# Expert stages with the up and down products of neighbouring blocks interleaved

## The chip, the cores and the metric

The kernel runs on one core of a Trainium2 chip. The metric is the device time of one execution in microseconds, taken as the median of several runs.

## The reference, cut to what matters

Two layers work on 16 x 100 tokens of width 256. Each layer is a cross attention and a mixture of experts. The change touches only the two expert computations:

```python
# layer 0: 16 experts, capacity 250 tokens each, hidden width 512
xs = flat[idx]                                   # tokens gathered for this expert
y = (silu(xs @ w1) * (xs @ w3)) @ w2             # then weighted and added back
# layer 1: 8 experts, hidden width 1024, top 2 of 8
y = gelu(flat @ w1[e].T + b1[e]) @ w2[e].T + b2[e]
```

In layer 1 the kernel computes only the routed tokens, packed into 20 blocks of 256 rows; each block belongs to one expert, whose matrices are fetched for it.

## The kernel before, in words

The program is a row of phases, each with its own semaphores and a barrier behind it: attention, routing, shared experts, `invert` (which tokens go where), `experts_phase`, `combine_phase`, and the same again for layer 1. `experts_phase` (L1678) is the one that changes; it runs once for layer 0 (16 blocks of 250 rows, `FC` = 4 chunks of 128 hidden columns) and once for layer 1 (20 blocks of 256 rows, `FC` = 8 chunks).

Every fp32 operand of a product is split into a high part (rounded to fp32r) and a low part (the rest), and `three_products` (L443) adds high x high, high x low and low x high in PSUM. So the work of a block n is:

- **GpSimd** gathers the token rows into `xs` by indirect DMA (`rows_of`, L1776), two issues a block. It copies the row numbers into a small `which` tile first (L1766). In layer 1 it also issues the indirect loads of the expert's matrices (L1806) and biases (L1813).
- **TensorE** transposes `xs` into `psX` (`turn`, L1824: four transposes).
- **ScalarE** rounds it to `xsT_high` (L1861), and rounds each raw weight matrix to its high part (L1866). **VectorE** makes the low parts: `xsT_low` (L1898) and the weights' (L1902). In layer 0 the low part of the third (down) matrix is made by GpSimd (L1784).
- **TensorE** runs the up products, `FC` chunks, into `ps1` (and `ps3` in layer 0), two buffers each. In layer 0 ScalarE applies silu (L1876), VectorE multiplies (L1908), ScalarE rounds (L1879) and VectorE subtracts (L1915). In layer 1 ScalarE applies gelu (L1883), and VectorE rounds (L1913) and subtracts (L1915). The result is `hid`, high and low, of which there is one buffer.
- **TensorE** runs the down products over all chunks of `hid` for two halves of the rows into `psY`, and VectorE takes `psY` to `ys` (L1922, L1924), which SyncE's queue stores (L1748).

The order on every engine is written out: `step` does all of block n, and at its end prepares block n+1 (`split`). TensorE does all up chunks of block n, the transposes of block n+1, and all down products of block n. ScalarE does the nonlinear part of block n, then x and all weight matrices of block n+1; VectorE does likewise and then takes y. The raw weights have one buffer, the split weights two. Loops run over pairs of blocks (`Fori`); the last pair is written out. A phase starts with `ph.credit()`, a block of its own in which SyncE raises every semaphore by one, so that waits inside the loops can be written with a loop register. `TableLoad.ahead` (L437) runs a one-column activation ahead of every second block, which loads ScalarE's table.

Of the kernel before, what the change touches and what calls it, by code (L numbers as in the profile page):

```python
# [23 lines left out]
P = 128  # L24
# [403 lines left out]


class TableLoad:  # L430


    def __init__(self, ph, function):
        self.nc, self.half, self.function = ph.nc, ph.core.half, function
        self.scratch, self.done = ph.sb("table_scratch", [P, 1]), ph.sem("table_done")

    def ahead(self, act, n):  # L437

        act.wait_ge(self.done, CREDIT + n)
        self.nc.scalar.activation(self.scratch[:], self.half[:, 0:1], self.function).then_inc(self.done, 2)  # L440
# [1237 lines left out]
def experts_phase(core, layer, tokens, blocks=None):  # L1678

# [12 lines left out]
    NW = len(names)  # L1692
    LOW_BY_DVE = 2 if layer == 0 else NW
    shapes = [[P, KD, FF]] * (NW - 1) + [[P, FC, D]]
    with Phase(core, f"experts{layer}") as ph:
        raw = [ph.sb(f"{n}_raw", sh) for n, sh in zip(names, shapes)]
        w = [[[ph.sb(f"{n}_{part}{q}", sh, R) for part in ("high", "low")] for n, sh in zip(names, shapes)] for q in range(2)]
        xs = [ph.sb(f"xs{q}", [HALF, 2, D]) for q in range(2)]
        xsT = [[ph.sb(f"xsT_{part}{q}", [P, KD, SL], R) for part in ("high", "low")] for q in range(2)]
        hid = [ph.sb(f"hid_{part}", [P, FC, SL], R) for part in ("high", "low")]  # L1700
        whole = ph.sb("whole", [P, 2, SL])
        ys = [ph.sb(f"ys{q}", [HALF, 2, D]) for q in range(2)]
        ps1, psX, psY = ([ph.ps(f"{n}{j}") for j in range(2)] for n in ("ps1", "psX", "psY"))
        w_in = [ph.plain(f"w_in{j}") for j in range(NW)]
        x_in, b_in = ([ph.plain(f"{n}{q}") for q in range(2)] for n in ("x_in", "b_in"))
        w_high, w_low = ([ph.sem(f"{n}{j}") for j in range(NW)] for n in ("w_high", "w_low"))
        y_out, done, turned = ([ph.sem(f"{n}{q}") for q in range(2)] for n in ("y_out", "done", "turned"))
        xsT_high, xsT_low, multiplied, taken, hid_high, hidden, y_ready, y_taken = (ph.sem(n) for n in (
            "xsT_high", "xsT_low", "multiplied", "taken", "hid_high", "hidden", "y_ready", "y_taken"))
        passed, pool_passed, which_ready = (ph.sem(n) for n in ("passed", "pool_passed", "which_ready"))  # L1710
        if layer == 0:
            ps3 = [ph.ps(f"ps3{j}") for j in range(2)]
            act1 = ph.sb("act1", [P, 2, SL])
            silu = ph.sem("silu")
# [4 lines left out]
        which = ph.sb("which", [P, 2, 5, 1], I32)  # L1719
        NWHICH = 2 if layer == 0 else 5  # L1720
        table = TableLoad(ph, ACT.Silu if layer == 0 else ACT.Gelu)
        ph.credit()

        def steps(engine, step):

            with engine.Fori(0, NX // 2 - 1) as i:
                step(2 * i, i, 0, True)
                step(2 * i + 1, i, 1, True)
            step(NX - 2, NX // 2 - 1, 0, True)
            step(NX - 1, NX // 2 - 1, 1, False)  # L1730

        with nc.Block() as block:
            @block.sync
            def _(sync):
                def load(n):

                    for j, name in enumerate(names if layer == 0 else ()):

                        sync.wait_ge(w_low[j], CREDIT + n)
                        sync.sem_inc(passed, 1)  # L1740
                        sync.dma_start(raw[j][:], ins[f"L0_ffn_{name}"][bass.ds(n, 1)].rearrange(
                            "e (k p) f -> p (e k) f", p=P)).then_inc(w_in[j], 16)

                def store(n, q):

                    sync.wait_ge(y_taken, CREDIT + n + 1)
                    sync.sem_inc(passed, 1)
                    sync.dma_start(result[bass.ds(n * SL, SL), :].rearrange("(h p) d -> p h d", p=HALF), ys[q][:]).then_inc(y_out[q], 16)  # L1748

                for n in range(2):  # L1750
                    load(n)
                with sync.Fori(1, NX // 2) as i:
                    for q in range(2):
                        load(2 * i + q)
                        store(2 * i + q - 2, q)
                for q in range(2):
                    store(NX - 2 + q, q)
                for q in range(2):
                    sync.wait_ge(y_out[q], CREDIT + 16 * (NX // 2))

            @block.gpsimd
            def _(pool):
                def pick(n, q, first, cols, src, rows=P):

                    for k, col in enumerate(cols):
                        pool.tensor_copy(which[0:rows, q, first + k, :], src(col)).then_inc(which_ready, 1)  # L1766
                    pool.wait_ge(which_ready, CREDIT + n * NWHICH + first + len(cols))
                    pool.sem_inc(pool_passed, 1)

                def rows_of(n, i, q):  # L1770

                    pool.wait_ge(turned[q], CREDIT + i)
                    pool.sem_inc(pool_passed, 1)
                    pick(n, q, 0, (2 * n, 2 * n + 1), lambda col: tokens[0:HALF, bass.ds(col, 1)], HALF)
                    for h in range(2):
                        pool.indirect_dma_start(xs[q][:, h, :], None, core.rows, bass.IndirectOffsetOnAxis(  # L1776
                            ap=which[0:HALF, q, h, :], axis=0)).then_inc(x_in[q], 16)

                def split(n, q):

                    for j in range(LOW_BY_DVE, NW):
                        pool.wait_ge(w_high[j], CREDIT + n + 1)
                        pool.sem_inc(pool_passed, 1)
                        pool.tensor_tensor(w[q][j][1][:], raw[j][:], w[q][j][0][:].bitcast(F32), ALU.subtract).then_inc(w_low[j], 1)  # L1784

                if layer == 0:
                    for q in range(2):
                        rows_of(q, 0, q)
                    with pool.Fori(1, NX // 2) as i:
                        for q in range(2):  # L1790
                            rows_of(2 * i + q, i, q)
                            split(2 * i + q - 2, q)
                    for q in range(2):
                        split(NX - 2 + q, q)
                    return
                with pool.Fori(0, NX // 2) as i:
                    for q in range(2):
                        n = 2 * i + q
                        rows_of(n, i, q)
                        for j, name in enumerate(names):  # L1800

                            pool.wait_ge(w_low[j], CREDIT + n)
                            pool.sem_inc(pool_passed, 1)
                            if j == 0:
                                pick(n, q, 2, (n,), lambda col: blocks[:, 0, bass.ds(col, 1)])
                            pool.indirect_dma_start(raw[j][:].rearrange("p k f -> p (k f)"), None, ins[f"L1_ffn_{name}"],  # L1806
                                                    bass.IndirectOffsetOnAxis(ap=which[:, q, 2, :], axis=0)).then_inc(w_in[j], 16)

                        pool.wait_ge(done[q], CREDIT + i)
                        pool.sem_inc(pool_passed, 1)  # L1810
                        pick(n, q, 3, (0, 1), lambda k: blocks[:, k, bass.ds(n, 1)])
                        for k, (dst, name) in enumerate(((b1[q], "b1"), (b2[q], "b2"))):
                            pool.indirect_dma_start(dst[:], None, ins[f"L1_ffn_{name}"], bass.IndirectOffsetOnAxis(  # L1813
                                ap=which[:, q, 3 + k, :], axis=0)).then_inc(b_in[q], 16)

            @block.tensor
            def _(pe):
                def turn(n, i, q):
                    pe.wait_ge(x_in[q], 32 * (i + 1))
                    if not isinstance(n, int) or n > 1:  # L1820
                        pe.wait_ge(xsT_low, CREDIT + n - 1)
                    for k in range(KD):
                        for h in range(2):
                            last = nc.tensor.transpose(psX[q][:, k * SL + h * HALF:k * SL + (h + 1) * HALF],  # L1824
                                                       xs[q][:, h, k * P:(k + 1) * P], core.ident[0:HALF, 0:HALF])
                    last.then_inc(turned[q], 1)

                def step(n, i, q, more):
                    pe.wait_ge(xsT_low, CREDIT + n + 1)
                    for j in range(NW - 1):  # L1830
                        pe.wait_ge(w_low[j], CREDIT + n + 1)
# [8 lines left out]
                    if more:  # L1840
                        turn(n + 1, i + q, 1 - q)
# [256 lines left out]
```

## Time and profile before

| what | value |
|---|---|
| median of 3 runs | 2091.57 us (2086.28 to 2097.26) |
| the profiled execution | 2090.06 us, its span 2088.2 us |
| TensorE (PE) busy | 1634.7 us, 78% of the span |
| VectorE (DVE) busy | 1289.6 us, 62% |
| ScalarE (ACT) busy | 1019.8 us, 49% |
| GpSimd (POOL) busy | 907.6 us, 43% |
| granted TensorE clock, mean | 0.898 of full speed |

The shares are means over many stages with different limits, so they say little of the expert stages. Those are read by themselves: by the busy time in their windows, by what an engine waited for, and by the order of instructions in one block. PE is TensorE's matmul row, whose busy time contains the overlap of pipelined matmuls; the distance between the starts of two matmuls is the better measure of its pace. The 1.9 us between span and time of the profiled execution lie around the program.

### The profile page before, as it was taken

The page shows a single profiled execution, that of the slowest core. Times are in us where ns is not written, and L with a number is a line of the kernel's source. Part 1 is how long each engine was busy: PE and PEld are TensorE (multiplying, and loading weights), DVE is VectorE, ACT ScalarE, POOL GpSimd, SP SyncE. Part 2 cuts the span into 40 slices and gives each one's busy share as a digit, 9 for nine tenths or more (in the row PEclk, how much of TensorE's full clock was granted, in tenths as well). Part 3 has the DMA queues.
Part 4 walks back from the last instruction along what each step waited for, and adds up shares of the span by engine and source line. Part 5 has one row for each costly group of instructions (what it writes and reads, how often), then busy time and mean ns, then how long its engine had stood idle before and what let it go on. Part 6 is the DMA issues. An engine that isn't in the chain of part 4 may idle for free. (4 is left out here: it accounts for less than half of the span.)

```text
span 2088.2 us, 44734 instructions
## 1 busy us (share of the span) xinstructions
PE 1634.7 (78%) x15006; PEld 1328.9 (64%) x15006; DVE 1289.6 (62%) x3146; ACT 1019.8 (49%) x2430; POOL 907.6 (43%) x900
## 2 busy tenths in 40 slices
PE   1899997369965886048999999999999537988940
PEld 1777775357755876036777777777777427888940
DVE  3577777556654664555566656666555447888855
ACT  1577775232204554046666666656665306666620
POOL 1555551110004452545456644565453106666634
PEclk9899999579978999569999999999999658999985
DMA  2100000120005663310000000000000015555622
GB/s 64 32 26 26 26 19 2 40 66 1 0 0 158 193 180 114 107 48 15 9 9 9 10 15 9 9 9 16 9 2 2 1 38 201 209 191 185 204 91 69
DMA packets 72525, 125.81 MB, mean 60 GB/s; under 512 B 16894, under 2 KB 52458, under 8 KB 67242
## 3 DMA queue, kind: packets, MB, share of 16 engines
q1 hardware_dynamic: 54890, 63.07, 9.9%
q0 software_dynamic: 17472, 60.60, 8.9%
q8 instruction: 98, 1.61, 0.3%
q14 instruction: 65, 0.53, 0.1%
HBM read 108.95 MB, written 14.64 MB: 59 GB/s over the span
## 5 line engine op out<-in xcount | busy, mean ns | idle before, releaser
L1159 DVE CUSTOM_DVE_ANT_0 L_xattn_wq<-attn_psS,attn_off 100x361 f32<-100x361 f32 x256 | 135.6, 530 | 222.6 <-PE attn_psS L1018 222.5
L1106 ACT ACTIVATE L_xattn_wo<-L_xattn_wq,attn_least 100x361 f32<-100x361 f32 x256 | 153.0, 598 | 135.1 <-DVE attn_least L1159 134.3
L1285 POOL TENSOR_TENSOR attn_rms<-attn_rms,minus_half 128x16 f32<-128x16 f32 (+1 forms) x64 | 186.6, 2915 | 5.3
L692 ACT ACTIVATE attn_probs<-attn_masked,attn_least 100x361 f32<-100x361 f32 x256 | 151.5, 594 | 22.8 <-DVE attn_least L739 14.9
L739 DVE CUSTOM_DVE_ANT_0 attn_masked<-attn_psS,attn_off 100x361 f32<-100x361 f32 x256 | 121.0, 525 | 14.4 <-PE attn_psS L593 14.4
L745 DVE COPY attn_probsT<-attn_psT 128x300 f32<-128x300 f32 x224 | 96.3, 465 | 54.0 <-PE attn_psT L603 54.0
L448 PE MATMUL experts_ps<-experts_xsT_high,experts_w_high 128*128 128x256 f32 x320 | 98.9, 309 | 35.6 <-ACT experts_whole L1883 24.9
L1024 PEld LDWEIGHTS attn_psT<-identity,L_xattn_wo 100*128 100x128 f32 (+1 forms) x768 | 80.8, 151 | 68.9 <-issue 65.7
L1915 DVE TENSOR_TENSOR experts_hid_low<-experts_whole,experts_hid_high 128x256 fp32r<-128x256 f32 (+1 forms) x224 | 96.5, 431 | 38.9 <-ACT experts_hid_high L1879 33.5
L1165 DVE COPY attn_probsT<-attn_psT 128x300 f32<-128x300 f32 x256 | 119.4, 466 | 1.3 <-PE attn_psT L1024 1.2
L1902 DVE TENSOR_TENSOR experts_w_low<-experts_w_raw,experts_w_high 128x2048 fp32r<-128x2048 f32 x40 | 91.6, 2297 | 41.4 <-ACT experts_w_high L1866 41.3
L1144 DVE TENSOR_REDUCE attn_sums<-L_xattn_wq 128x8 f32<-128x512 f32 (+2 forms) x128 | 85.1, 675 | 50.8 <-ACT L_xattn_wq L1080 50.8
L1883 ACT ACTIVATE experts_whole<-experts_ps,experts_b 128x256 f32<-128x256 f32 x160 | 74.9, 473 | 82.0 <-PE experts_ps L450 46.5
L448 PE MATMUL attn_psP<-attn_wv_high,attn_ctxT_high 128*128 128x512 f32 (+3 forms) x288 | 112.5, 391 | 1.7 <-ACT attn_v L678 1.0
L1776 POOL DMA_INDIRECT experts_xs<-rows_dram,experts_which x72 | 94.8, 1316 | 41.7 <-POOL experts_which L1766 29.7
L1018 PE MATMUL attn_psS<-attn_kT,attn_qT 64*100 64x361 f32 x512 | 109.3, 504 | 1.9 <-DVE attn_least L1159 1.9
L1024 PE MATMUL attn_psT<-identity,L_xattn_wo 100*128 100x100 f32 (+1 forms) x768 | 108.8, 261 | 1.1 <-ACT L_xattn_wo L1106 1.0
L449 PE MATMUL attn_psP<-attn_wv_low,attn_ctxT_high 128*128 128x512 f32 (+3 forms) x288 | 103.6, 360 | 0.0
L450 PE MATMUL attn_psP<-attn_wv_high,attn_ctxT_low 128*128 128x512 f32 (+3 forms) x288 | 103.5, 359 | 0.0
L392 PE MATMUL norm_a_psT<-identity,norm_a_stage 100*128 100x100 f32 x64 | 14.8, 387 | 111.3 <-DVE norm_a_stage L353 111.3
L1078 ACT COPY L_xattn_raw<-attn_psP 128x512 f32<-128x512 f32 (+2 forms) x128 | 75.0, 586 | 54.5 <-PE attn_psP L450 52.4
L603 PE MATMUL attn_psT<-identity,attn_probs 100*128 100x100 f32 (+1 forms) x768 | 97.0, 263 | 1.3 <-ACT attn_probs L692 1.1
(360 smaller groups left out, 5559.7 us busy)
## 6 DMA issues: line engine op xcount, KB each, us to landing
experts_ew_raw<-in_L_ffn_ew_dram SPq DMA_DIRECT2D x48, 512.0 KB, 4.8
attn_ctx_raw<-in_ctx_dram SPq DMA_DIRECT2D x32, 361.0 KB, 3.0
results_dram<-experts_ys SPq DMA_DIRECT2D x20, 256.0 KB
results_dram<-experts_ys SPq DMA_DIRECT2D x16, 250.0 KB
rows_dram<-x_normed SPq DMA_DIRECT2D x2, 1600.0 KB
shared_w<-in_L_ffn_sw_dram SPq DMA_DIRECT2D x6, 512.0 KB, 6.4
x_tokens<-in_x_dram SPq DMA_DIRECT2D x1, 1600.0 KB
out_dram<-x_tokens SPq DMA_DIRECT2D x4, 400.0 KB
```

The costliest lines, as they stand in the source:

```text
L448: nc.tensor.matmul(out, left_high, right_high, start=start, stop=False)
L449: nc.tensor.matmul(out, left_high, right_low, start=False, stop=False)
L450: return nc.tensor.matmul(out, left_low, right_high, start=False, stop=stop)
L603: last = nc.tensor.transpose(psT[i % 2][0:n, t * S:(t + 1) * S], probs[:, i % 8, k0:k0 + n], core.ident[0:S, 0:S])
L692: nc.scalar.activation(probs[:, i % 8, :], masked[:, i % 4, :], ACT.Exp, bias=least[:, q, h:h + 1], scale=-1.0, accum_out=total[:, q, h:h ...
L739: nc.vector.tensor_tensor_reduce(masked[:, i % 4, :], psS[g][0:S, 0:KEYS], off[:, q, :], 1.0, 3e38, ALU.add, ALU.min, least[:, q, h:h + 1] ...
L1018: nc.tensor.matmul(psS[g][0:S, 0:KEYS], qT[rows, c, :], kT[rows, c, :], start=True, stop=True).then_inc(scored, 1)
L1024: last = nc.tensor.transpose(psT[h % 2][0:n, t * S:(t + 1) * S], probs[:, h % 4, k0:k0 + n], core.ident[0:S, 0:S])
L1106: nc.scalar.activation(probs[:, i % 4, :], masked[:, i % 2, :], ACT.Exp, bias=least[:, h:h + 1], scale=-1.0, accum_out=total[:, h:h + 1]). ...
L1159: nc.vector.tensor_tensor_reduce(masked[:, i % 2, :], psS[i % 2][0:S, 0:KEYS], off[:, b % 2, :], 1.0, 3e38, ALU.add, ALU.min, least[:, h:h ...
L1165: nc.vector.tensor_copy(probsT[:, i % 4, :, :], psT[i % 2][:, 0:3 * S].rearrange("p (t s) -> p t s", t=3)).then_inc(probsT_ready, 1)
L1285: pool.tensor_tensor(rms[0:rows, t, :], rms[0:rows, t, :], core.half[0:rows, 0:HEADS], ALU.pow).then_inc(rms_ready, 1)
```

## The change

`experts_phase` is rewritten; `TableLoad` is removed.

- TensorE's order becomes: for each block n and chunk f, the up products of chunk f of block n, then two of the 2 x `FC` down chunks of block n-1. The transposes of block n+1 come in the middle of the chunks. One round more than there are blocks does the last block's down products.
- ScalarE's and VectorE's weight splits are laid between the chunks by a table (`work`): the up matrices of block n+1 first, then the down matrix of block n, then x of block n+1. VectorE takes y of block n-2. In layer 1 a matrix is split in two cuts, and every second chunk of `hid` is rounded by ScalarE instead of VectorE. The last cut of the down matrix gets its low part from GpSimd: in layer 0 all of it, as before, in layer 1 half of it, which is new.
- The raw weights get a second buffer, and so does `hid`; `whole` has four instead of two. Loads are asked for two blocks ahead: the up matrices' before the store, the down matrix's behind it.
- All loops are unrolled, so the credit block, the `which` copies and the table loads ahead are gone.

The core of the diff:

```diff
+                def split_down(n):
+                    pool.wait_ge(w_high[UP], CUTS * (n + 1))
+                    high, low = w[n % 2][UP]
+                    pool.tensor_tensor(cut(low, UP, CUTS - 1), cut(raw[n % 2][UP], UP, CUTS - 1), cut(high, UP, CUTS - 1).bitcast(F32),
+                                       ALU.subtract).then_inc(down_low, 1)
...
+                for n in range(NX):
+                    if n + 2 < NX:
+                        rows_of(n + 2)
+                        if layer == 1:
+                            for j in range(UP):
+                                load(n + 2, j)
+                    if layer == 1:
+                        if n + 1 < NX:
+                            load_b1(n + 1)
+                    split_down(n)
+                    if layer == 1:
+                        if n + 2 < NX:
+                            load(n + 2, UP)
+                        load_b2(n)
...
+                turn(0)
+                for n in range(NX + 1):
                     for f in range(FC):
...
+                        if n < NX:
+                            up(n, f)
+                        if f == FC // 2 - 1 and n + 1 < NX:
+                            turn(n + 1)
+                        if n:
+                            for g in range(2 * f, 2 * f + 2):
+                                down(n - 1, g)
...
+                work = {0: [0, 1], 1: ["down"], 2: ["x"]} if layer == 0 else {0: [(0, 0)], 1: [(0, 1)], 2: [("down", 0)], 3: [("down", 1)], 4: ["x"]}
+                for j in range(UP):
+                    for k in range(CUTS):
+                        round_weights(0, j, k)
+                round_x(0)
+                for n in range(NX):
                     for f in range(FC):
...
+                        nonlinear(n, f)
+                        before = n * FC + f - 1
+                        if before >= 0 and by_act(before % FC):
+                            round_hid(*divmod(before, FC))
+                        for item in work.get(f, ()):
...
+                work = {0: [0], 1: [1], 2: ["x", "y"]} if layer == 0 else {1: [(0, 0)], 2: [(0, 1)], 3: [("down", 0)], 5: ["x"], 6: ["y"]}
...
+                for n in range(NX):
+                    for f in range(FC):
+                        m = n * FC + f
+                        if layer == 0:
+                            gate(n, f)
+                        if m:
+                            split_hid(*divmod(m - 1, FC))
```

`round_weights`, `round_x` and `round_hid` are ScalarE's roundings, `split_x`, `split_hid` and `gate` VectorE's subtractions and its product with silu; `take_y` is VectorE's copy of `psY`. The down products of a block wait at their first chunk for the down matrix's low part (`down_low`) and for y of the block before last; the up products of a block wait at their first chunk for `xsT_low` and the up matrices.

## Rows read from the trace of the kernel before

**Rows 1.** Windows: layer 0's and layer 1's blocks, busy per engine, clock, DMA share.

```profile
core 0: us, PE busy (x) PEld busy (x) DVE busy (x) ACT busy (x) POOL busy (x), PEclk, DMA share, GB/s
...
656.00:824.00 168.00, 140.30 (x1136) 134.15 (x1136) 102.24 (x179) 94.03 (x183) 75.22 (x64) 1.00 0.58 174
...
1746.00:2012.00 266.00, 238.53 (x1892) 229.51 (x1890) 211.64 (x378) 160.22 (x223) 157.83 (x194) 1.00 0.54 187
```

**Rows 2.** The tile `ys`: min/median/max ns, first and last start.

```profile
L1924 DVE TENSOR_TENSOR experts_ys<-experts_psY,experts_b x20: 678/684/692, 1746.6 to 2012.0; 128x512 f32<-128x512 f32 x20
L1922 DVE COPY experts_ys<-experts_psY x16: 682/684/692, 656.2 to 824.0; 125x512 f32<-125x512 f32 x16
```

**Rows 3.** Waits in layer 0's stage, 640 to 825: total us, times, longest.

```profile
PE experts_ps L448 <- DVE experts_ew_low L1902: 26.8, 16, 4.2
```

**Rows 4.** Waits in layer 1's stage, 1731 to 2013.

```profile
PE experts_ps L448 <- ACT experts_whole L1883: 24.9, 27, 2.2
```

**Rows 5.** Timeline of PE inside one block of layer 0: start, duration.

```profile
702.08 0.28 PE L448 MATMUL experts_ps<-experts_xsT_high,experts_ew_high 128*128 128x250 f32 x1
...
707.21 0.28 PE L450 MATMUL experts_ps<-experts_xsT_high,experts_ew_low 128*128 128x250 f32 x1
707.33 0.59 PE L1824 MATMUL experts_psX<-identity,experts_xs 125*128 125x125 f32 x4
```

**Rows 6.** Timeline of PE: the first up product of each layer's stage.

```profile
644.01 0.57 PE L448 MATMUL experts_ps<-experts_xsT_high,experts_ew_high 128*128 128x250 f32 x1 [4.20 <-DVE experts_ew_low L1902]
...
1730.83 0.58 PE L448 MATMUL experts_ps<-experts_xsT_high,experts_w_high 128*128 128x256 f32 x1 [8.20 <-DVE experts_w_low L1902]
```

**Rows 7.** Groups by line, 640 to 850 us: busy us, mean ns, idle before.

```profile
L1866 ACT CAST experts_ew_high<-experts_ew_raw 128x1024 fp32r<-128x1024 f32 x48 | 47.1, 1048 | 0.0
...
L1784 POOL TENSOR_TENSOR experts_ew_low<-experts_ew_raw,experts_ew_high 128x1024 fp32r<-128x1024 f32 x16 | 38.7, 2418 | 17.6 <-ACT experts_ew_high L1866 17.2
L1902 DVE TENSOR_TENSOR experts_ew_low<-experts_ew_raw,experts_ew_high 128x1024 fp32r<-128x1024 f32 x32 | 37.8, 1222 | 4.3 <-ACT experts_ew_high L1866 4.3
...
L1915 DVE TENSOR_TENSOR experts_hid_low<-experts_whole,experts_hid_high 128x250 fp32r<-128x250 f32 x64 | 26.9, 420 | 33.5 <-ACT experts_hid_high L1879 33.5
L1908 DVE TENSOR_TENSOR experts_whole<-experts_ps,experts_act 128x250 f32<-128x250 f32 x64 | 26.8, 419 | 31.4 <-ACT experts_act L1876 29.9
L1879 ACT CAST experts_hid_high<-experts_whole 128x250 fp32r<-128x250 f32 x64 | 25.7, 402 | 34.5 <-DVE experts_whole L1908 34.5
L1876 ACT ACTIVATE experts_act<-experts_ps 128x250 f32<-128x250 f32 x64 | 24.3, 380 | 43.0 <-PE experts_ps L450 39.5
...
L1898 DVE TENSOR_TENSOR experts_xsT_low<-experts_psX,experts_xsT_high 128x500 fp32r<-128x500 f32 x16 | 10.9, 678 | 13.9 <-ACT experts_xsT_high L1861 13.1
```

**Rows 8.** Groups by line, 1730 to 2030 us (layer 1).

```profile
L1883 ACT ACTIVATE experts_whole<-experts_ps,experts_b 128x256 f32<-128x256 f32 x160 | 74.9, 473 | 82.0 <-PE experts_ps L450 46.5 <-DVE experts_hid_low L1915 35.3 <-issue 0.2
...
L1915 DVE TENSOR_TENSOR experts_hid_low<-experts_whole,experts_hid_high 128x256 fp32r<-128x256 f32 x160 | 69.6, 435 | 5.5
...
L1806 POOL DMA_INDIRECT experts_w_raw<-in_L_ffn_w_dram,experts_which x38 | 49.4, 1300 | 21.3 <-POOL experts_which L1766 15.5 <-issue 5.8
L1913 DVE CAST experts_hid_high<-experts_whole 128x256 fp32r<-128x256 f32 x160 | 48.7, 304 | 10.1 <-DVE experts_ys L1924 6.3 <-ACT experts_whole L1883 1.9
L1776 POOL DMA_INDIRECT experts_xs<-rows_dram,experts_which x37 | 45.5, 1231 | 20.3 <-POOL experts_which L1766 14.5 <-issue 5.8
```

**Rows 9.** Timelines of POOL and DVE: three pairs of instructions that overlap in time.

```profile
500.23 1.89 POOL L1608 TENSOR_TENSOR shared_x_low<-x_normed_T,shared_x_high 128x800 fp32r<-128x800 f32 x1
...
501.26 1.30 DVE L1669 TENSOR_TENSOR shared_hid_low<-shared_whole,shared_hid_high 128x400 fp32r<-128x400 f32 x1
...
1856.50 2.33 POOL L1766 COPY experts_which<-blocks 128x1 int32 x1 [2.05 <-DVE experts_w_low L1902]
...
1856.49 2.29 DVE L1902 TENSOR_TENSOR experts_w_low<-experts_w_raw,experts_w_high 128x2048 fp32r<-128x2048 f32 x1 [0.24 <-ACT experts_w_high L1866]
...
1057.64 2.90 POOL L1285 TENSOR_TENSOR attn_rms<-attn_rms,minus_half 100x16 f32<-100x16 f32 x1
...
1058.75 1.21 DVE L1151 TENSOR_TENSOR L_xattn_raw<-L_xattn_raw,attn_rms 128x1024 f32<-128x1024 f32 x1
```

More of the change, by code:

```diff
@@ L1717, in experts_phase, with cut, by_act, wait_split @@
             b2 = [ph.sb(f"b2_{q}", [P, D]) for q in range(2)]
[L1719 to L1730, printed above, removed]
+        def cut(buf, j, k):
+            n = buf.shape[1] // CUTS
+            return buf[:, k * n:(k + 1) * n, :]
+        def by_act(f):
+            return layer == 0 or f % 2 == 1
+        def wait_split(engine, n, j):
+            if j < UP:
+                engine.wait_ge(w_low[j], CUTS * (n + 1))
+            else:
+                engine.wait_ge(down_low, n + 1)
+                if layer == 1:
+                    engine.wait_ge(w_low[j], n + 1)
         with nc.Block() as block:
@@ L1734, in _ @@
             def _(sync):
[L1735 to L1755, printed above, removed]
+                def load(n, j):
+                    if n > 1:
+                        wait_split(sync, n - 2, j)
+                    sync.dma_start(raw[n % 2][j][:], ins[f"L0_ffn_{names[j]}"][n].rearrange("(k p) f -> p k f", p=P)).then_inc(w_in[n % 2][j], 16)
@@ L1756, in _ @@
                 for q in range(2):
-                    store(NX - 2 + q, q)
-                for q in range(2):
-                    sync.wait_ge(y_out[q], CREDIT + 16 * (NX // 2))
+                    sync.wait_ge(y_out[q], 16 * (NX // 2))
             @block.gpsimd
             def _(pool):
[L1763 to L1774, printed above, removed]
-                    for h in range(2):
[L1776 to L1814, printed above, removed]
@@ L1891, in _ @@
+                round_hid(NX - 1, FC - 1)
             @block.vector
@@ new lines, in split_weights, with gate @@
+                def split_weights(n, j, k):
+                    dve.wait_ge(w_high[j], CUTS * n + k + 1)
+                    high, low = w[n % 2][j]
+                    v.tensor_tensor(cut(low, j, k), cut(raw[n % 2][j], j, k), cut(high, j, k).bitcast(F32), ALU.subtract).then_inc(w_low[j], 1)
+                def gate(n, f):
+                    m = n * FC + f
+                    dve.wait_ge(first_ready, m + 1)
+                    if m > 3:
+                        dve.wait_ge(split, m - 3)
+                        dve.wait_ge(rounded_by_act, m - 3)
+                    v.tensor_tensor(whole[:, m % 4, :], ps3[f % 2][:, 0:SL], act1[:, f % 2, :], ALU.mult).then_inc(taken, 1)
@@ new lines, in split_hid @@
+                def split_hid(n, f):
+                    m = n * FC + f
+                    if by_act(f):
+                        dve.wait_ge(rounded_by_act, m + 1 if layer == 0 else (m + 1) // 2)
+                    else:
+                        dve.wait_ge(taken, m + 1)
+                        if n > 1:
+                            dve.wait_ge(y_ready, n - 1)
+                        v.tensor_copy(hid[n % 2][0][:, f, :], whole[:, m % 4, :]).then_inc(rounded, 1)
+                        dve.wait_ge(rounded, m // 2 + 1)
+                    v.tensor_tensor(hid[n % 2][1][:, f, :], whole[:, m % 4, :], hid[n % 2][0][:, f, :].bitcast(F32), ALU.subtract).then_inc(split, 1)
```

262 lines of the change are left out of this document (155 added, 107 removed).

## The prediction

> **What bounds the kernel now.** I read the page for the stages, then the windows of the two expert stages, the waits in each, the order of instructions in one block, and the groups by line for prices. In both stages the clock is granted in full (1.00, the 2.4 GHz level), and TensorE is busy 140.3 of 168 us and 238.5 of 266 us, busier than any other engine [rows 1]. The starts of y give the period of a block: layer 0 (824.0 - 656.2) / 15 = 11.19 us, layer 1 (2012.0 - 1746.6) / 19 = 13.97 us [rows 2].
>
> What it would be if TensorE never waited: in a stall-free run the starts of 45 products go from 702.08 to 707.21, so 5.13 / 44 = 0.1166 us for 250 columns; scaled to 256 columns that is 0.1194. The four transposes show 0.59 with overlap; I take 0.35 to 0.4 [rows 5]. Layer 0 has 48 up and 24 down products: 48 x 0.1166 + 24 x 0.1194 + 0.4 = 8.9 us. Layer 1 has 96: 96 x 0.1194 + 0.4 = 11.9 us. So 2.3 and 2.1 us of a block are waiting. In layer 0, TensorE waits at the first up product of each of the 16 blocks for the low part of the second up matrix, 26.8 us in all [rows 3]: the weights are split behind the last chunk, in the down products' 2.9 us. In layer 1 it waits for gelu, 24.9 us [rows 4], and gelu for VectorE's `hid` (35.3 us) [rows 8]: VectorE, 211.6 of 266 us busy [rows 1], is still splitting weights when the next block's chunks arrive.
>
> **The change part by part.** *Removed from the path:* both waits. Up matrices are split a whole block ahead, and a chunk's up products have the down pair (6 x 0.119 = 0.7 us) beside them, so the nonlinear part of chunk f has 0.7 + 1.4 + 0.7 us (layer 0) or 0.7 us x 3 (layer 1) until its PSUM buffer is wanted. It takes 0.38 + 0.42 (silu, product) or 0.47 (gelu) [rows 7, 8]. TensorE's own work stays the same.
>
> *Work of the others.* Layer 0: the same instructions; VectorE 102.2 / 15 = 6.8 us, ScalarE 94.0 / 15 = 6.3 us a block [rows 1], both under 8.9. Layer 1, VectorE: three half matrices at 1.22, x and y at 0.68, four roundings at 0.304, eight subtractions at 0.435 [rows 7, 8]: 3.66 + 1.36 + 1.22 + 3.48 = 9.7 us. ScalarE: 4 x 1.05 + 0.57 + 8 x 0.47 + 4 x 0.40, about 10.1 us. GpSimd: two gathers at 1.23, two weight loads at 1.30, two bias loads priced no higher than those, each with the 0.3 us that stands before an issue (5.8 us over 19), and the new half matrix at 2.42 [rows 7, 8]: 3.06 + 3.20 + 3.20 + 2.42 = 11.9 us as an upper value. Three engines come near TensorE's 11.9.
>
> *The lock.* Rows 9 carry the forecast. VectorE's subtraction of two SBUF tensors at 501.26 ended at 502.56, 0.44 behind GpSimd's subtraction, which ran from 500.23 to 502.12; 400 elements cost about 0.55 by themselves at the rate of 1.22 for 1024 [rows 7]. So it stood until GpSimd was done. The other way round, GpSimd's copy of one column lasted 2.33 us beside VectorE's 2.29 us subtraction [rows 9]. Before, GpSimd's 2.42 us split fell in VectorE's idle time. Interleaved, there is none: VectorE stops at its next SBUF-only operation for up to 2.4 us, and behind that operation stands `xsT_low` of the next block.
>
> Layer 0, time 0 at the block's first up product: result of chunk 0 at 1.6; ScalarE then does silu 0.38, rounding 0.40, two matrices 2.1, silu, rounding, and the down matrix 1.05: 6.3 at the latest, about 6.0 since queued instructions start slightly before the one ahead ends. VectorE is then in the second up matrix until 6.7 to 6.95. GpSimd gets in: until 9.1 to 9.4. The product of chunk 2 reads PSUM and passes; the subtraction of chunk 1 waits, then 0.42 + x 0.68 gives 10.2 to 10.5, where 8.9 was wanted. I take a period of 10.3.
>
> Layer 1 in the same way: ScalarE has rounded the second down cut at 7.3 (7.8 with whole durations); VectorE is in its down cut until 8.4 (8.85); GpSimd until 10.8 (11.25); then subtraction 3, chunk 4's pair, x: 0.43 + 0.74 + 0.68, so 12.6 (13.1). I take 12.7. GpSimd's own circle gives nearly this: y of n-2 frees the bias load, then gathers, weight load, bias load, up to 7.9 us, its split 2.4, VectorE's 2.9 from there to y: 13.2 as upper value.
>
> The Trainium skill (SBUF — State Buffer, "SBUF: two separate sides") says that such a pair of operations excludes each other for the whole instruction. One row differs: VectorE's 1024-element subtraction took 1.21 us inside GpSimd's 2.90 us power operation on 16 columns [rows 9]. So what counts here is the time in which GpSimd reads. A split of 1024 elements reads all along, so both readings leave the 2.4 us.
>
> *Added, and costed at nothing:* second raw buffers and loads two blocks ahead; the DMA share goes from 0.58 and 0.54 [rows 1] to 0.58 x 11.19 / 10.3 = 0.63 and 0.54 x 13.97 / 12.7 = 0.59. If loads came late, ScalarE would stand in front of the up matrices, with some 2 us of cover in layer 1. SyncE's queue is moved so that the down load stands behind the store, which waits for y; it is wanted a block later. GpSimd's queue has the new split in front of the down load and the biases' load behind a wait for y; gathers and up loads stand behind that. Straight code instead of loops: no trace row prices it; bounds, a few us gained by the missing branches and `which` copies, or a few lost to fetching; I take 0. The Trainium skill (Runtime: NRT & Kernel Launch, "Instruction fetch mechanics") says that straight code is fetched ahead and a taken branch breaks this; nothing in the sum uses it.
>
> *Start of a stage.* Layer 0's first up product came at 644.01, layer 1's at 1730.83, both behind a weight split [rows 6]. Now weights are split before x instead of behind it: in layer 0 that removes about 4.0 us (two to three ScalarE casts of 1.05 and a split of 1.22 [rows 7], and no `which` copies or credit block). In layer 1 the load is issued about 2 us earlier, and halves overlap: 2.3. Bounds 2 and 9 together; I take 6.3.
>
> **The sum.** Stage length, first up product to the end of the last y. Before: 824.7 - 644.0 = 180.7 and 2012.7 - 1730.8 = 281.9. After, layer 0: 15 x 10.3 + 8.9 (last block, no x to wait for) + 4.0 (last chunk's nonlinear path 1.8, five down chunks 1.8, y 0.7, less the steady part) = 167.4: gain 13.3. Layer 1: 19 x 12.7 + 11.8 + 5.9 (16 down chunks x 0.36, y, less the steady part) = 259.0: gain 22.9. With the starts 6.3: 42.5 us. The profiled execution took 2090.06, 1.9 above its span and 1.5 below the median: 2090.1 - 42.5 = 2047.6, say **2047**.
>
> **The rivals.**
> 1. *TensorE sets the pace* in both stages: the lock costs nothing because the split finds gaps. For it: every engine's own sum is under TensorE's. Against: rows 9. 15 x 8.9 + 12.9 = 146.4 (gain 34.3), 19 x 11.9 + 17.7 = 243.8 (38.1), starts 6.3: 2011. Chance 0.20.
> 2. *GpSimd sets the pace of layer 1.* Its sum of 11.9 has the stretching of before in it, but its waits for its own split and for y add idle time. At 13.4 us a block: 1806.3 + 19 x 13.4 = 2061 (1806.3 is the sum without layer 1's period). Chance 0.19.
> 3. *The same, beyond 15.0 us*, the point at which 1806.3 + 19 x P passes 2091: if each of its six issues stands behind a VectorE operation of 0.4 to 1.2 us, it gains 3 to 4 us: 15.6, 2103, slower. Against: this trace, with VectorE as busy in layer 1, has means of 1.2 to 1.3 for an issue. Chance 0.07; between 14.5 and 15.5, no measurable change, 0.06.
> 4. *The change doesn't do what it says*: x of n+1 or `hid` serializes the engines so that down products find no cover. The chunk order leaves a whole slot for each; this would show as rival 2's time and is inside its chance.
>
> The forecast has 0.48.
>
> **Numbers.** 2047. Low end 2009, which takes in rival 1; high end 2072, which takes in rival 2 up to 14.0 us a block. 0.5% is 10 us, about what a measurement of this kernel can tell: faster 0.87, within 0.06, slower 0.07.
>
> **What would show it.** Periods of y near 10.3 and 12.7. TensorE waiting at the first up product of a block for `xsT_low`, about 1.3 and 0.8 us each time, and hardly for anything else. VectorE subtractions of `hid` of 2 to 2.8 us, one per block, ending about 0.4 behind GpSimd's split. Rival 1: none of these waits, periods 8.9 and 11.9. Rivals 2 and 3: TensorE waiting for down weights, ScalarE for raw weights, GpSimd busy over 90%. The forecast is wrong if VectorE's long subtraction is absent, or if a DMA landing ends TensorE's waits.

## The result, and the profile after

The changed kernel took 2042.81 us (median of 4 runs, 2036.8 to 2046.3) against 2092.56 us before: a ratio of 0.9764, with a 95% interval of 0.9737 to 0.9791. Forecast: 2047 in a range of 2009 to 2072. Its profiled span is 2035.0 us, 53.2 below that of before.

The windows of the two expert stages in the changed kernel (columns as in [rows 1], which they answer to):

```profile
650.00:790.00 140.00, 130.71 (x1064) 127.77 (x1064) 111.47 (x169) 82.78 (x168) 72.14 (x41) 0.98 0.68 197
1740.00:1945.00 205.00, 202.69 (x1667) 199.73 (x1666) 180.79 (x283) 149.32 (x281) 149.76 (x111) 1.00 0.66 213
```

TensorE's busy share rose from 84% to 93% in layer 0 and from 90% to 99% in layer 1. What it waits for in layer 0 is now one thing, x of the next block (answers to [rows 3]; window 650 to 790):

```profile
PE experts_ps L435 <- DVE experts_xsT_low L1915: 10.0, 13, 2.9
```

In layer 1, gelu, for which it stood 24.9 us [rows 4], no longer makes it wait.

I measure a stage from the end of VectorE's cast of the token list, which both kernels have in the same place, to the end of the last y; a period is the distance between two starts of `xsT_low`'s subtraction.

| | layer 0: stage, usual period | layer 1: stage, usual period |
|---|---|---|
| before | 197.3 us, 11.25 | 299.9 us, 13.9 (mean of two alternating) |
| changed | 179.4 us, 9.64 | 268.2 us, 12.30 |
| gain | 17.9 | 31.7 |

These are 49.6 of the 53.2 us. The other 3.6 lie in parts of the program that the change doesn't touch, and are not its work. The profiled execution of the changed kernel took 2036.80 us, 6.0 less than its median, and that of before 2090.06, 2.5 less; so the medians differ by 49.75 us, and sums of stages go with the 53.2.

One block of layer 0 in the changed kernel, from the timelines of GpSimd, VectorE and TensorE:

```profile
708.06 2.85 POOL L1775 TENSOR_TENSOR experts_ew_low<-experts_ew_raw,experts_ew_high 128x1024 fp32r<-128x1024 f32 x1 [3.86 <-ACT experts_ew_high L1864]
...
701.48 0.67 DVE L1915 TENSOR_TENSOR experts_xsT_low<-experts_psX,experts_xsT_high 128x500 fp32r<-128x500 f32 x1
...
707.43 1.22 DVE L1921 TENSOR_TENSOR experts_ew_low<-experts_ew_raw,experts_ew_high 128x1024 fp32r<-128x1024 f32 x1
708.97 0.42 DVE L1929 TENSOR_TENSOR experts_whole<-experts_ps,experts_act 128x250 f32<-128x250 f32 x1 [0.32 <-ACT experts_act L1872]
709.30 1.88 DVE L1941 TENSOR_TENSOR experts_hid_low<-experts_whole,experts_hid_high 128x250 fp32r<-128x250 f32 x1
711.11 0.67 DVE L1915 TENSOR_TENSOR experts_xsT_low<-experts_psX,experts_xsT_high 128x500 fp32r<-128x500 f32 x1
...
711.83 0.38 PE L435 MATMUL experts_ps<-experts_xsT_high,experts_ew_high 128*128 128x250 f32 x1 [0.49 <-DVE experts_xsT_low L1915]
```

This is the predicted picture. GpSimd's split is asked for at 708.06 and ends at 710.91, which is 2.26 us after VectorE's weight split ends at 708.65, about its own length: I read from this that it got in there. The product of chunk 2, which reads PSUM, passes. The subtraction behind it takes 1.88 instead of 0.42 us and ends 0.27 after GpSimd. x follows, and TensorE starts 0.05 behind x. The period is 711.11 - 701.48 = 9.63.

One block of layer 1 (GpSimd, VectorE, TensorE's weight loads):

```profile
1837.41 3.03 POOL L1775 TENSOR_TENSOR experts_w_low<-experts_w_raw,experts_w_high 128x1024 fp32r<-128x1024 f32 x1
...
1838.12 2.60 DVE L1941 TENSOR_TENSOR experts_hid_low<-experts_whole,experts_hid_high 128x256 fp32r<-128x256 f32 x1
...
1841.30 0.68 DVE L1915 TENSOR_TENSOR experts_xsT_low<-experts_psX,experts_xsT_high 128x512 fp32r<-128x512 f32 x1
1841.90 0.42 DVE L1941 TENSOR_TENSOR experts_hid_low<-experts_whole,experts_hid_high 128x256 fp32r<-128x256 f32 x1
1842.24 0.68 DVE L1953 TENSOR_TENSOR experts_ys<-experts_psY,experts_b 128x512 f32<-128x512 f32 x1
...
1843.15 0.19 PEld L435 LDWEIGHTS experts_psY<-experts_w_high,experts_hid_high 128*128 128x128 f32 x1 [0.31 <-issue]
```

The long subtraction is there, 2.60 us. But x is ready at 1841.98, and the first weight load of the up products that need it starts at 1842.05: x comes in time, by 0.07 us. TensorE stops somewhere else, 0.31 us ahead of its first down product, and the profile names no releaser. VectorE ends y at 1842.92, 0.23 us before TensorE goes on. The gap comes once a block (waits, window 1740 to 1945):

```profile
PEld experts_psY L435 <- issue: 5.3, 17, 0.3
```

### The profile page after: what moved, and what is told of

It is laid out like the page before. It is cut to its first block and busy times, and to the rows that moved or that the text cites. A ratio compares the mean times of both kernels' runs of the same rounds, so it can differ in the third digit from the quotient of the medians.

```text
span 2035.0 us, 43168 instructions
## 1 busy us (share of the span) xinstructions
PE 1624.1 (80%) x15006; PEld 1326.3 (65%) x15006; DVE 1294.4 (64%) x3086; ACT 1019.9 (50%) x2524; POOL 910.8 (45%) x788
## 3 DMA queue, kind: packets, MB, share of 16 engines
q1 hardware_dynamic: 54890, 63.07, 10.3%
## 5 line engine op out<-in xcount | busy, mean ns | idle before, releaser
L1941 DVE TENSOR_TENSOR experts_hid_low<-experts_whole,experts_hid_high 128x256 fp32r<-128x256 f32 (+1 forms) x224 | 162.2, 724 | 31.5 <-ACT experts_hid_high L1885 28.5
L726 DVE CUSTOM_DVE_ANT_0 attn_masked<-attn_psS,attn_off 100x361 f32<-100x361 f32 x256 | 120.9, 524 | 11.4 <-PE attn_psS L580 11.4
L1751 POOL DMA_INDIRECT experts_xs<-rows_dram,tokens x72 | 82.3, 1143 | 78.9 <-issue 48.7
L1864 ACT CAST experts_w_high<-experts_w_raw 128x1024 fp32r<-128x1024 f32 x80 | 83.6, 1046 | 48.4 <-DMA experts_w_raw<-in_L_ffn_w_dram,blocks 48.4
L435 PE MATMUL experts_ps<-experts_xsT_high,experts_w_high 128*128 128x256 f32 x320 | 92.4, 289 | 10.7 <-DVE experts_xsT_low L1915 9.3
```

The costliest lines, as they stand in the source:

```text
L435: nc.tensor.matmul(out, left_high, right_high, start=start, stop=False)
L726: nc.vector.tensor_tensor_reduce(masked[:, i % 4, :], psS[g][0:S, 0:KEYS], off[:, q, :], 1.0, 3e38, ALU.add, ALU.min, least[:, q, h:h + 1] ...
L1941: v.tensor_tensor(hid[n % 2][1][:, f, :], whole[:, m % 4, :], hid[n % 2][0][:, f, :].bitcast(F32), ALU.subtract).then_inc(split, 1)
```

## The experiments

All edits are to the changed kernel. "Changed" below is that kernel: span 2035.0, periods 9.64 and 12.30, stages 179.4 and 268.2 us.

**1. GpSimd's split given to VectorE.**

```diff
-                    pool.tensor_tensor(cut(low, UP, CUTS - 1), ..., ALU.subtract).then_inc(down_low, 1)
+                    return
...
-                work = {0: [0], 1: [1], 2: ["x", "y"]} if layer == 0 else {1: [(0, 0)], 2: [(0, 1)], 3: [("down", 0)], 5: ["x"], 6: ["y"]}
+                work = {0: [0], 1: [1], 2: ["x", ("down", 0), "y"]} if layer == 0 else {1: [(0, 0)], 2: [(0, 1)], 3: [("down", 0)], 5: ["x", ("down", 1)], 6: ["y"]}
```

Expected:

> VectorE makes the whole low part of the down matrix, behind x in its order; GpSimd makes none, so no instruction of GpSimd reads SBUF tensors beside VectorE's subtractions. Theory A (in layer 0 the exclusion between GpSimd's split and VectorE's subtractions sets the period of 9.63 us, in layer 1 TensorE's own order does at 12.30): the long subtraction of hid (1.9 to 2.6 us) falls to 0.42; layer 0's period falls to 9.0 to 9.2, layer 1's stays at 12.3; in all 7 to 10 us less than the changed kernel, about 2033 to 2036. Theory B (TensorE waits in layer 0 because VectorE has too much to do, whoever excludes whom): VectorE gets 1.22 us more a block, layer 0 stays at 9.6 or rises, and the time is the same or up to 10 us more. Theory C (the weight loads set layer 0's period): no change, 2043.

Measured: 2019.23 us, ratio to before 0.9646 (0.9627 to 0.9664), whose interval lies wholly below the changed kernel's. Periods 8.88 and 11.95, stages 163.6 and 259.9. The windows:

```profile
650.00:785.00 135.00, 133.99 (x1146) 133.67 (x1144) 114.24 (x196) 87.84 (x183) 34.35 (x26) 1.00 0.65 206
1720.00:1930.00 210.00, 209.79 (x1757) 209.61 (x1755) 173.14 (x313) 156.38 (x299) 129.50 (x99) 1.00 0.65 219
```

VectorE has more work of its own and TensorE hardly waits any more: it is busy 99% and 99.9%. So B (too much work on VectorE) and C (loads) fall, and A stands for layer 0. GpSimd's queue is freed by the same edit; that this is not what helped layer 0 is left to run 2. A also said that layer 1 would stay at 12.30; it fell by 0.35 a block, so GpSimd's split cost something there too. The gain of some 24 us is about three times what A named. Layer 0 gave 15.8: 15 x 0.76 = 11.4 from the period, the rest mostly from three blocks that were longer than usual in the changed kernel (10.55, 12.08 and 10.70 us, see below) and weren't here. Layer 1 gave 8.3, about 17 x 0.35 = 6 of it from the period.

**2. GpSimd's split done twice.** The two are separated by a wait for the first.

```diff
+                    for sem in (twice, down_low):
...
+                        if sem is twice:
+                            pool.wait_ge(twice, n + 1)
```

> GpSimd does its split of the down matrix twice, so the exclusion doubles. Theory A: the long subtraction of hid grows from 2.6 to 5 us or comes twice; layer 0's period grows by the full 2.4 to 2.9 us to 12.1 to 12.5; layer 1 had about 0.5 us to spare before x, so it grows by about 1.9 us to 14.2; together 40 + 36 = 76 us more than the changed kernel, about 2115. Theory C (loads): GpSimd's work is hidden in layer 0 and the time grows by less than 40 us.

Measured: 2101.55 us (one run). Layer 1's period went to 14.5 and 16.0 in turn, more than expected; layer 0's stayed at 9.64, which A had at 12.1 or more. The timelines of VectorE and GpSimd in layer 0 say why:

```profile
703.37 1.62 DVE L1945 TENSOR_TENSOR experts_hid_low<-experts_whole,experts_hid_high 128x250 fp32r<-128x250 f32 x1
704.91 0.67 DVE L1919 TENSOR_TENSOR experts_xsT_low<-experts_psX,experts_xsT_high 128x500 fp32r<-128x500 f32 x1
705.50 0.68 DVE L1954 COPY experts_ys<-experts_psY 125x512 f32<-125x512 f32 x1
706.09 0.40 DVE L1933 TENSOR_TENSOR experts_whole<-experts_ps,experts_act 128x250 f32<-128x250 f32 x1
706.42 1.09 DVE L1945 TENSOR_TENSOR experts_hid_low<-experts_whole,experts_hid_high 128x250 fp32r<-128x250 f32 x1
...
701.85 5.38 POOL L1777 TENSOR_TENSOR experts_ew_low<-experts_ew_raw,experts_ew_high 128x1024 fp32r<-128x1024 f32 x2 [1.35 <-ACT experts_ew_high L1868]
```

x, y and the product all read PSUM and ran at their usual length inside GpSimd's second split, which went on until 707.23. Only the next SBUF-only subtraction was caught (1.09), and nothing due soon stands behind it. So in layer 0 it is not GpSimd's time as such that is paid, but the part of it that falls on an SBUF-only operation with something urgent behind it. In layer 1, where most of VectorE's operations are of that kind, both splits catch one ahead of x, a subtraction and then a rounding (0.43 and 0.29 us by themselves):

```profile
1858.64 2.61 DVE L1945 TENSOR_TENSOR experts_hid_low<-experts_whole,experts_hid_high 128x256 fp32r<-128x256 f32 x1
1861.17 2.47 DVE L1943 CAST experts_hid_high<-experts_whole 128x256 fp32r<-128x256 f32 x1
...
1857.92 5.57 POOL L1777 TENSOR_TENSOR experts_w_low<-experts_w_raw,experts_w_high 128x1024 fp32r<-128x1024 f32 x2
```

**3. The interleaving undone, the rest kept.**

```diff
                     for f in range(FC):
                         if n < NX:
                             up(n, f)
...
-                        if n:
-                            for g in range(2 * f, 2 * f + 2):
-                                down(n - 1, g)
+                    if n:
+                        for g in range(2 * FC):
+                            down(n - 1, g)
```

> The new order of splits, the second buffers and the straight code stay; only TensorE's order changes: all up products of block n, then all down products of block n-1. Theory A (the chunkwise interleaving gives ScalarE and VectorE the time of a down pair per chunk, and with the splits laid between the chunks this is needed): layer 0's period 10.5, because chunk 3 has to wait for the silu behind two weight roundings; layer 1's up phase lasts as long as ScalarE's 8.7 us of roundings and gelu, plus 5.8 us of down products, about 14.5; in all 13 + 42 = 55 us more than the changed kernel, about 2095. Theory D (preparing weights a block ahead is what brought the gain, not the interleaving): 2045 to 2050.

Measured: 2089.46 us (one run), all but the time before. Layer 0 didn't move (9.63, stage 179.5), against the expected 10.5. Layer 1's period is 15.02, stage 317.0, 49 us more than the changed kernel and 17 more than before. TensorE waits there for gelu, which stands behind the weight roundings (window 1740 to 1930):

```profile
PE experts_ps L435 <- ACT experts_whole L1878: 22.6, 51, 0.6
```

So D (only the preparation ahead counts) holds in layer 0, as long as GpSimd's split is there (run 7 takes it away), and A in layer 1.

**4. The own down matrix split first.**

```diff
-                work = {0: [0, 1], 1: ["down"], 2: ["x"]} ... {0: [(0, 0)], 1: [(0, 1)], 2: [("down", 0)], 3: [("down", 1)], 4: ["x"]}
+                work = {0: ["down", 0], 1: [1], 2: ["x"]} ... {0: [("down", 0)], 1: [("down", 1)], 2: [(0, 0)], 3: [(0, 1)], 4: ["x"]}
```

with VectorE's table in layer 1 in the same order. There its up matrix's cuts also move to later chunks, from 1 and 2 to 3 and 4, so layer 1 has two changes at once.

> Only the order of the weight splits changes: the own down matrix first, then the next up matrices, on ScalarE and VectorE; GpSimd still makes its part. Theory A: GpSimd's split begins about 2 us earlier in a block of layer 0 and lies ahead of the time in which x of the next block is due, so x is no longer late: layer 0's period 9.0 to 9.3, layer 1's 12.3; 5 to 9 us less than the changed kernel. If only VectorE's total of own and excluded time counts (6.8 + 2.4 of 9.6), the place doesn't matter: no change, 2043.

Measured: 2058.15 us, ratio 0.9836 (0.9819 to 0.9852): slower than the changed kernel, against both expectations. Periods 9.98 and 13.30. VectorE's and GpSimd's timelines, layer 0:

```profile
709.57 2.59 DVE L1921 TENSOR_TENSOR experts_ew_low<-experts_ew_raw,experts_ew_high 128x1024 fp32r<-128x1024 f32 x1 [1.44 <-ACT experts_ew_high L1864]
...
708.68 2.40 POOL L1775 TENSOR_TENSOR experts_ew_low<-experts_ew_raw,experts_ew_high 128x1024 fp32r<-128x1024 f32 x1 [3.63 <-ACT experts_ew_high L1864]
```

GpSimd's split did move ahead of x, but it now catches the first up matrix's subtraction (2.59 instead of 1.22), and that one starts after 1.44 us of waiting for ScalarE, which rounds the down matrix first. VectorE works in order, so a delay ahead of x is a delay of x wherever it sits. In layer 1 TensorE now waits for x too, 10.9 us over 15 blocks of the window 1760 to 1960; which of the two changes there did it stays open.

**5. y taken earlier in layer 1.**

```diff
-                ... {1: [(0, 0)], 2: [(0, 1)], 3: [("down", 0)], 5: ["x"], 6: ["y"]}
+                ... {1: [(0, 0)], 2: [(0, 1)], 3: [("down", 0)], 4: ["y"], 5: ["x"]}
```

> Only layer 1's order on VectorE changes: y of block n-2 is taken behind chunk 3's subtraction instead of behind x. In the changed kernel TensorE stands 0.3 us once a block ahead of its first down product, and the take of y ends 0.2 us before it goes on. Theory E (that wait is for y, which the exclusion between GpSimd's split and VectorE's subtractions makes late): the gap disappears, but x of the next block comes 0.6 us later and has about 0.4 to 0.5 us to spare, so layer 1's period falls from 12.30 to 11.95 or stays within 0.2 of 12.2 with a wait for x instead. Theory F (the gap is the time TensorE's queue needs for four waits in a row): the gap stays at 0.3, and the period is 12.3 or more.

Measured: 2044.74 us (one run), period 12.57. The gap ahead of the first down product is gone, as E says and F excludes. In its place TensorE waits for x, which y has pushed back:

```profile
1810.34 0.39 PE L435 MATMUL experts_ps<-experts_xsT_high,experts_w_high 128*128 128x256 f32 x1 [0.36 <-DVE experts_xsT_low L1915]
```

The order was named rightly, the price too low: 12.57 where 11.95 to 12.4 was expected. The expectation gave x 0.4 to 0.5 us to spare; by the rows of the block above it had 0.07, and y puts 0.6 us ahead of it. Together with run 1: in layer 1 of the changed kernel VectorE with the excluded time is just too slow, and x and y compete for being the late one.

**6. Block 1's matrices held back at the start of layer 0.**

```diff
                     for n in range(2):
+                        if n == 1:
+                            sync.wait_ge(x_in[0], 32)
                         for j in range(UP + 1):
                             load(n, j)
```

> Only the start of layer 0's expert stage changes: the three matrices of block 1 are loaded once the first gather has landed. In the changed kernel x of block 0 comes 15.7 us behind the token list, 2.5 us later than before, with six instead of three matrices under way. Theory G (the six loads slow the first gather): x of block 0 at 11 to 13 us behind the token list, a gain of 3 to 4 us in this place alone; the matrices of block 1 still arrive in time. Rival: the gather lands as late as before because the three matrices of block 0 already fill the engines: no gain, 15.7.

Measured: 2036.15 us (one run). The subtraction of x of block 0 starts 637.61 - 626.22 = 11.4 us behind the token list, instead of 15.7: G holds. The stage is 176.5 instead of 179.4 us, so 2.9 of the 4.3 us reach its end. The whole time, of one run, can't be told from the changed kernel's (its fastest took 2036.8). The transposes of block 0, in the changed kernel and in this one:

```profile
638.58 1.09 PE L1810 MATMUL experts_psX<-identity,experts_xs 125*128 125x125 f32 x4 [14.14 <-DMA experts_xs<-rows_dram,tokens]
```

```profile
635.86 1.10 PE L1812 MATMUL experts_psX<-identity,experts_xs 125*128 125x125 f32 x4 [9.87 <-DMA experts_xs<-rows_dram,tokens]
```

**7. Blockwise order with VectorE's split** (the edits of runs 1 and 3 together).

> TensorE's order blockwise (all up products, then all down products of the block before) together with the split of the down matrix on VectorE. Theory H (in layer 0 the chunkwise interleaving is worth nothing, the gain comes from weights prepared a block ahead, and GpSimd's split hid that in the blockwise run): layer 0's period 8.9 to 9.1 as with interleaving. Rival: without GpSimd's split, TensorE waits for silu behind the weight roundings: 9.4 to 10. Layer 1: 14.5 to 15.0 in either case, as in the blockwise run, because gelu stands behind the weight roundings there.

Measured: 2079.62 us (one run), periods 9.30 and 15.03. In layer 0 the interleaving is worth 0.42 us a block once GpSimd's split is out of the way, between the two answers; beside GpSimd's split it is worth nothing, because x is later than that anyway. Layer 1 is as in run 3.

**8. A version from the findings**: run 1, run 6, and in layer 1 the first up matrix asked for ahead of the first gathers.

```diff
+                if layer == 1:
+                    load(0, 0)
                 rows_of(0)
```

> The version from the findings: VectorE makes the low part of the down matrix, block 1's matrices in layer 0 wait for the first gather, and in layer 1 the first up matrix is asked for ahead of the first gathers. Periods 8.87 and 11.95 as with VectorE's split alone (2019 us); the start of layer 0 gives 3 to 4 us, the start of layer 1 about 2.5 us: 2012 to 2015. If gather and matrices only share one bandwidth, what the gather gains the matrices lose and it stays at 2019.

Measured: 2015.84 us (6 runs), ratio to before 0.9639 (0.9616 to 0.9662): 3.6% below before, and below the changed kernel. From run 1 (0.9627 to 0.9664) it can't be told apart, so the total doesn't decide between the two expectations; the stages do, in part. Layer 0's stage is 160.8 against 163.6; layer 1's 259.6 against 259.9: the earlier x there (10.8 instead of 13.1 us behind the token list) was given back by the next block, which took 13.57 instead of 11.75 us.

**9. The interleaving kept, all weight splits behind the last chunk.**

```diff
+                work = {FC - 1: ["x", 0, 1, "down"]} if layer == 0 else {FC - 1: ["x", (0, 0), (0, 1), ("down", 0), ("down", 1)]}
...
+                work = {FC - 1: ["x", 0, 1, "y"]} if layer == 0 else {FC - 1: ["x", (0, 0), (0, 1), ("down", 0), "y"]}
```

> The other half of the change alone: TensorE's chunkwise interleaving stays, but ScalarE and VectorE do all weight splits behind the last chunk of a block, as the kernel before did (x, next up matrices, down matrix). Theory J (the interleaving is only worth something with the splits laid between the chunks, because the down products no longer stand between the last chunk and the next block's first): layer 0: the last silu at about 8.8 us, then roundings, x 0.57, two matrices 2.1 and a split 1.22, so the next block starts at 13.0; layer 1: gelu at 11.9, x, two halves and a split: 15.6; in all 15 x 3.4 + 19 x 3.3 = 114 us more than the changed kernel, about 2155, slower than before. Rival (interleaving by itself removes the waits): below 2092.

Measured: 2283.89 us (one run), 9% above before; periods 14.7 and 16.0 in turn, and 20.5. J names the right side and too small a size. Two things were left out of its sum. In layer 1 GpSimd's split, now last, holds up the down products as well, and the waits are long enough for the clock to fall: the windows show 0.83 and 0.82 of full speed, where the changed kernel has 0.98 and 1.00.

```profile
PE experts_psY L435 <- POOL experts_w_low L1775: 15.1, 7, 2.4
```

```profile
650.00:790.00 140.00, 102.67 (x706) 101.07 (x706) 60.13 (x110) 55.21 (x112) 46.08 (x27) 0.83 0.44 132
1800.00:1950.00 150.00, 106.38 (x724) 103.30 (x722) 73.25 (x126) 69.02 (x129) 60.35 (x49) 0.82 0.39 133
```

## Why the prediction was right, and where its steps missed

- **What bound the kernel before**: right. With the weights prepared ahead, the wait of [rows 3] is gone, and with the interleaving that of [rows 4]. Runs 3 and 9 show what each half does. Splits behind the last chunk under interleaved products are far slower than either kernel; in layer 1 the interleaving carries the gain (without it 15.02 a block), in layer 0 the preparation ahead does.
- **TensorE's own pace, 8.9 and 11.9**: right. Run 1, in which TensorE hardly waits, has 8.88 and 11.95.
- **The lock in layer 0**: the mechanism is right, down to the operation that passes (the product) and the one that is caught. The size was off: 10.3 forecast, 9.63 measured. From the rows of the block above, with the first up product at 702.20, VectorE's weight split ends at 6.45 (6.7 to 6.95 forecast), GpSimd at 8.7 (9.1 to 9.4), x at 9.6 (10.2 to 10.5). I had added whole durations where queued instructions overlap a little at each hand-over. TensorE's wait for x is accordingly 0.5 us in the block above, not 1.3.
- **The lock in layer 1**: this step failed. It said that x would be 0.8 us late each block and the period 12.7. x was in time, and what TensorE waited for was y of an earlier block (run 5, in which the gap is gone), and the period was 12.30, only 0.35 us above that of run 1. The prediction looked only at x and never at TensorE's wait for y ahead of the first down product. The number suffered little because x was nearly late as well, with 0.07 us to spare: moving y ahead of x makes x the late one. That is luck and not a right reading.
- **The start of the stages**: 4.0 forecast for layer 0 and 2.3 for layer 1, 6.3 together. Measured from the token list to the first up product (before: 644.01 and 1730.83 [rows 6]): layer 0 from 16.7 to 16.4, a gain of 0.3; layer 1 from 17.9 to 13.9, a gain of 4.1. In layer 0 the step "second raw buffers, costed at nothing" hid a cost: six matrices instead of three were under way beside the first gather, which landed later. Run 6 takes the block-1 matrices away and x comes 4.3 us sooner.
- **Loads costed at nothing**: nearly so in layer 1. In layer 0 the median landing of a matrix rose from 4.8 to 7.4 us, and in the block of 10.70 us the up matrix came late (ScalarE's timeline):

```profile
714.84 1.05 ACT L1864 CAST experts_ew_high<-experts_ew_raw 128x1024 fp32r<-128x1024 f32 x1 [0.64 <-DMA experts_ew_raw<-in_L_ffn_ew_dram]
```

- **The sum**: the lengths from first up product to last y were 163.0 and 254.3 against 167.4 and 259.0 forecast, the starts gave 4.4 against 6.3; so the stages gave 17.7 + 27.6 + 4.4 = 49.7 us where 42.5 were forecast. That leaves the stages 7.2 us better than forecast: lengths forecast 9.1 too long, starts 1.9 too good. That the median lies only 4 us from the forecast is partly luck: the profiled execution, from which the stages are read, is 10 us below it, and the median is 6.0 above that execution.
- **The rivals**: TensorE setting the pace (rival 1) was false for layer 0 and nearly true for layer 1 (12.30 against 11.9); it is true of run 1. GpSimd setting the pace (2 and 3): false. It was busy 149.8 of 205 us in layer 1's window and waited for y in most blocks.
- **Straight code instead of loops, costed at nothing**: no run changes it alone. Run 1 executes the same kind of straight code with TensorE busy 209.79 of 210 us, so fetching it stalls TensorE nowhere in that window. The profile page of the changed kernel has more instruction traffic, 118 and 76 packets against 98 and 65 before:

```profile
q8 instruction: 118, 1.93, 0.4%
q14 instruction: 76, 0.62, 0.1%
```

## What to carry to other kernels

When work of several engines is interleaved so closely that none is idle, an operation that cost nothing because another engine happened to be idle gets a price. Look for pairs of GpSimd and VectorE operations that both read only SBUF, and weigh giving the work to VectorE although GpSimd has time: here that was worth another 1.2%. Interleaving products and moving the preparation between the chunks are one change in two halves; the first half without the second made the kernel 9% slower, and the second without the first gave the gain only in the stage with few, long chunks.

## What the runs showed of the hardware

- GpSimd's split and VectorE's SBUF-only operations exclude each other, and they take turns: GpSimd gets in at the end of VectorE's current instruction, even if VectorE's next one is queued without a gap (layer 1, 1838.12), and between two splits VectorE gets one operation done (run 2, 1858.64). What waits shows a longer duration (1.88 and 2.60 us for 0.42), not idle time, so VectorE looks busier than it is. How long the exclusion lasts is shown for the split only, where it goes to its end. That it lasts as long as GpSimd reads is argued from one row of [rows 9], the 1.21 us subtraction inside the 2.90 us operation, and not shown. The Trainium skill (SBUF — State Buffer, "SBUF: two separate sides") puts VectorE's operations with two SBUF inputs into this lock, against GpSimd operations that read SBUF; the traces agree. In run 2, x, y and the product, which read PSUM and at most one SBUF tensor, kept 0.67, 0.68 and 0.40 us inside GpSimd's split. The rounding of `hid`, which has one SBUF input, was caught in layer 1 (2.47 us).
- Hardware-queue loads slow a gather from the software queue that was issued at the same time. From the end of the second gather's issue to the transposes it took 638.72 - 634.84 = 3.9 us before, with three matrices of 512 KB under way, and 638.58 - 629.91 = 8.7 us in the changed kernel with six. In run 6, which differs from the latter only in the loads of block 1, it took 635.86 - 631.47 = 4.4 us.
- A wait at the start of a stage can cost more than its own length. After 2.86 us of waiting for x in block 1 the granted clock was 0.50 (the 1.2 GHz level) and the products of the changed kernel started 0.21 us apart, where 0.117 is usual (2.4 GHz), and that block took 12.08 us. In run 1, with a wait of 1.0 us and a granted clock of 1.00, it took 8.27. The last line is the window 651.60 to 653.60, in the columns of [rows 1].

```profile
651.59 0.58 PE L435 MATMUL experts_ps<-experts_xsT_high,experts_ew_high 128*128 128x250 f32 x1 [2.86 <-DVE experts_xsT_low L1915]
651.97 0.41 PE L436 MATMUL experts_ps<-experts_xsT_low,experts_ew_high 128*128 128x250 f32 x1
652.18 0.41 PE L437 MATMUL experts_ps<-experts_xsT_high,experts_ew_low 128*128 128x250 f32 x1
...
651.60:653.60 2.00, 2.00 (x9) 2.00 (x10) 0.59 (x2) 0.00 (x0) 1.69 (x2) 0.50 0.65 181
```
